# A transformer block in macaron form: the value sets cleared on another engine

## The chip, the cores and the metric

The kernel runs on one Trainium2 chip, on its 8 NeuronCores at once, each with a program of its own data and without exchange between them. A core has TensorE (PE, matmuls), VectorE (DVE), ScalarE (ACT), GpSimd (POOL) and SyncE (SP, which issues the DMAs here). The metric is the time of an execution on the device, in microseconds, which is that of the slowest core; lower is better.

## The reference

For x of shape (2, 1024, 128) the reference computes three residual steps: half a feed-forward block, attention, and half the same feed-forward block again.

```python
x = x + 0.5 * ffn(layernorm(x))
x = x + attention(layernorm(x))          # causal, 16 heads of 8, rotary positions
x = x + 0.5 * ffn(layernorm(x))
```

The feed-forward block is a mixture of depths: a router gives each token a weight, and only the 127 tokens above the 128th largest weight are worked on; the others pass through as they are.

```python
weights = x @ router_w + router_b
thr = top_k(weights, 128)[-1]            # 127 tokens lie above it
x_sel = x[chosen in order of position]
q, k, v = heads of rmsnorm(x_sel) @ wq, wk, wv, with rope on q and k
o = softmax(q k^T / sqrt(8) + mask of the chosen) v @ wo
x1 = x_sel + o
x2 = x1 + gelu(rmsnorm(x1) @ w1) @ w2
out = x2 * weight at the chosen places, x elsewhere
```

## The kernel before

Four cores share a batch entry. Each does everything up to the last feed-forward block for its 1024 tokens, and of the last block's result the 32 columns that are its own. A token block is 128 tokens, and the program names NB = 8 of them. Every engine has a program written out by hand; semaphores hold the engines together, and nothing plans the order but the text of each program and, in the attention, a string of steps (STEPS) that all engines follow.

**The first feed-forward pass, `ffn(0)`.** VectorE takes moments of the tokens (L633 to L641), GpSimd raises the variance to -1/2 (L521), VectorE forms the router's weights (L647 to L655). TensorE turns them into rows (`weight_rows`), VectorE compares each block's weights with all later ones (`compare`, L662), and TensorE adds the comparisons up to ranks (`ranks`), with filler matmuls between (`keep_warm`). With the ranks (L680) VectorE builds the slot matrix: eight compares of a row of numbers with a column of ranks, one for each token block (`slots_t`, L682, a tensor_scalar from SBUF to SBUF in 32-bit floats). For each of the eight, TensorE multiplies the block's tokens in as soon as it is there (`gather`); VectorE copies the sum of it out as the chosen tokens (`xs`, L691). TensorE turns them (L1191), ScalarE copies them out scaled, as `ht` (L935), TensorE projects them to queries and keys, and VectorE rotates these (L710 to L714). Scores, softmax, values and the hidden layer follow.

**GpSimd meanwhile.** After its constants and the two deviations it reduces the angles of the rotation (`angles`), which ScalarE turns into sines (L926) before it loads the table of the exponential with a one-column activation (`early_exp`, L930). Then GpSimd sets `ones_row`, and after it three memsets prepare the operands of the value matmuls:

```python
P.memset(vs[:].rearrange("p h w -> p (h w)"), 0.0).then_inc(vs_clear, 1)
step(P.memset(v_set[:].rearrange("p n h w -> p (n h w)"), 0.0))
P.memset(v_set[:, :, :, HD].rearrange("p n h -> p (n h)"), 1.0).then_inc(v_set_clear, 1)
```

`vs` (128 x 16 x 32, f32) holds the chosen tokens' values in the feed-forward pass, `v_set` (128 x 8 x 16 x 32, f32; the profile writes it `v`) those of the attention. Each head has 8 columns of values in a group of 32; in `v_set` the ninth is a column of ones, by which the value matmul also gives the sum of the softmax. `step` makes GpSimd wait for its own instruction. ScalarE writes the values into `vs` at L952, after a wait for `vs_clear`, and into `v_set` in `values` (L1013), after a wait for `v_set_clear`. Behind the memsets GpSimd enters its own `ffn(0)`, whose first instruction (L528) waits for VectorE's mean square of the chosen tokens.

`ones_set` (128 x 1024, bf16) is set to one by VectorE at the start of the kernel (L796), and ScalarE reads it at L983.

**The attention and the second pass, `ffn(1)`.** Between the passes stand the projections, the split of queries and keys into three bf16 parts, and eight units of scores, exponentials and values. The second pass runs the same program as the first on the same shapes up to the projections, without the angles and the memsets.

Of the kernel before, what the change touches and what calls it, by code (L numbers as in the profile page):

```python
# [10 lines left out]
BATCH, T, D, H = 2, 1024, 128, 16  # L11
SHARE = CORES // BATCH
OWN = D // SHARE
HD = D // H
NB = T // 128
# [23 lines left out]
VW = 32  # L39
# [133 lines left out]
def build(nc, x_d, masks_d, pos_d, rw_d, rb_d, fqkv_d, fwo_d, fw1_d, fw2_d, ln1_d, ln2_d,  # L173
          wqk_d, bqk_d, wv_d, bv_d, wo_d, bo_d, rope_d, invf_d, out_d):
    f32, bf16, i32 = mybir.dt.float32, mybir.dt.bfloat16, mybir.dt.int32
    ACT, ALU, AX = mybir.ActivationFunctionType, mybir.AluOpType, mybir.AxisListType

    ctx = ExitStack()
    with ctx:
        def sb(name, shape, dt=f32):  # L180
            return ctx.enter_context(nc.sbuf_tensor(name, shape, dt))

        def sem(name):
            return ctx.enter_context(nc.semaphore(name))
# [3 lines left out]
        def bank(n, lo=0, hi=512):  # L188
            return psum[:, n, lo:hi]
# [9 lines left out]
        ones_set = sb("ones_set", [128, T], bf16)  # L199
# [64 lines left out]
        vs = sb("vs", [128, H, VW])  # L264
# [17 lines left out]
        v_set = sb("v_set", [128, NB, H, VW])  # L282
# [24 lines left out]
        ident_ready, consts_ready, ones_set_ready, v_set_clear = (  # L307
            sem("ident_ready"), sem("consts_ready"), sem("ones_set_ready"), sem("v_set_clear"))
# [11 lines left out]
        qk_ps, v_chosen_ps, qk_ready, vs_ready, vs_clear = sem("qk_ps"), sem("v_chosen_ps"), sem("qk_ready"), sem("vs_ready"), sem("vs_clear")  # L320
# [37 lines left out]
        def half(t, h):  # L358
            return t[:, HB * h:HB * h + HB]
# [90 lines left out]
        def _(gp):  # L450
            P = nc.gpsimd
            step = Step(gp, pool_step)
# [77 lines left out]
            def ffn(f):  # L530
                cols = columns[f]

                root(f, 0)

                gp.wait_ge(kt_ready, f + 1)
                hs = slice(H // 2, H // 2 + HG)
                P.tensor_tensor(ktm[:, hs], kt[:].unsqueeze(1).to_broadcast([128, HG, 128]),
                                headmask[:, hs].unsqueeze(2).to_broadcast([128, HG, 128]), ALU.mult).then_inc(ktm_ready_p, 1)

                gp.wait_ge(drop_ready, f + 1)  # L540
                gp.wait_ge(xn_ready, 2 * (f + 1))
                out = base[:, :, 0:cols]
                step(P.tensor_tensor(out, xn[:, :, 0:cols], drop[:].unsqueeze(2).to_broadcast([128, NB, cols]), ALU.mult))
                P.tensor_tensor(out, out, xa[:, :, 0:cols], ALU.add).then_inc(base_ready, 1)
                root(f, 1)
# [3 lines left out]
            angles()  # L549
            P.memset(ones_row[:], 1.0)  # L550

            P.memset(vs[:].rearrange("p h w -> p (h w)"), 0.0).then_inc(vs_clear, 1)
            step(P.memset(v_set[:].rearrange("p n h w -> p (n h w)"), 0.0))
            P.memset(v_set[:, :, :, HD].rearrange("p n h -> p (n h)"), 1.0).then_inc(v_set_clear, 1)
            ffn(0)
            for h in range(2):
                deviations(2 + h, h)
# [352 lines left out]
        def _(ac):  # L910
            A = nc.scalar

            def normalised_tokens(ks, done, x):
                for k in ks:
                    last = A.activation(xn[:, k, 0:D], x[:, k], ACT.Identity, bias=nmr[:, k:k + 1], scale=rstd[:, k:k + 1])  # L915
                last.then_inc(done, 1)

            def ffn(f):
                for n in range(2):
                    h = 1 - n  # L920
                    ac.wait_ge(nmr_ready, 2 * norm_of[f] + n + 1)
                    normalised_tokens(range(HB * h, HB * h + HB), xn_ready, xa)
                if f == 0:
                    ac.wait_ge(angles_ready, 1)
                    for k in range(2):
                        A.activation(trig[:, 2 * k], red2[:, k], ACT.Sin).then_inc(trig_ready, 1)  # L926
                if f == 0:

                    ac.wait_ge(trig_ready, 2)
                    A.activation(early_exp[:], red2[:, 0, 0:1], ACT.Exp)  # L930

                ac.wait_ge(ht_ps, f + 1)
                if f == 0:
                    ac.wait_ge(loaded_f, 16 * 6)
                A.activation(ht[:], bank(6, 0, D), ACT.Copy, scale=ln1[:, 0:1]).then_inc(ht_ready, 1)  # L935

                ac.wait_ge(kt_ps, f + 1)
                A.activation(kt[:], bank(2, 0, D), ACT.Copy).then_inc(kt_ready, 1)
                ac.wait_ge(qt_ps, f + 1)
                A.activation(qt[:], bank(6, D, 2 * D), ACT.Copy, scale=SCALE).then_inc(qt_ready, 1)  # L940
                ac.wait_ge(kt_ready, f + 1)
                for h in range(H - HG, H):
                    last = A.activation(ktm[:, h], kt[:], ACT.Copy, scale=headmask[:, h:h + 1])
                last.then_inc(ktm_ready_a, 1)
                ac.wait_ge(u_ps, f + 1)
                A.activation(umask[:].rearrange("p n s -> p (n s)"), bank(5), ACT.Copy).then_inc(u_ready, 1)

                ac.wait_ge(v_chosen_ps, f + 1)
                ac.wait_ge(rs_ready, 2 * f + 1)
                if f == 0:  # L950
                    ac.wait_ge(vs_clear, 1)
                A.activation(vs[:, :, 0:HD], bank(6, 3 * D, 4 * D).rearrange("p (h c) -> p h c", h=H), ACT.Copy,  # L952
                             scale=rs[:, 0:1]).then_inc(vs_ready, 1)
                for h in range(H):
                    ac.wait_ge(mx_ready, H * f + h + 1)
                    last = A.activation(prob[:, h, 0:KEEP], sc[:, h, 0:KEEP], ACT.Exp, bias=nmx[:, h:h + 1], scale=-1.0,  # L956
                                        accum_out=prob_sum[:, h:h + 1])
                    if h % HG == HG - 1 or h == H - HG // 2 - 1:
                        last.then_inc(exp_ready, 1)

                for n in range(2):
                    at = H - HG // 2 * (2 - n)
                    ac.wait_ge(pt_ps, 5 * f + 4 + n)
                    A.activation(pt[0:KEEP, at:at + HG // 2], psum[0:KEEP, TURNED[3 + n], 0:256].rearrange("p (h k) -> p h k", k=128),
                                 ACT.Copy).then_inc(pt_ready_a, 1)

                for n in range(2):
                    ac.wait_ge(slots_ps, 2 * f + n + 1)
                    A.activation(slots[:, TH * n:TH * n + TH], bank(SLOTS[n]), ACT.Copy).then_inc(slots_ready, 1)

                ac.wait_ge(x1t_ps, f + 1)
                A.activation(x1t[:], bank(2, 0, D), ACT.Copy, scale=ln2[:, 0:1]).then_inc(x1t_ready, 1)
                for n in range(2):
                    us = slice(F // 2 * n, F // 2 * n + F // 2)
                    ac.wait_ge(hid_ps, 2 * f + n + 1)
                    A.activation(usq[:, us], bank(HIDDEN[n], 0, F // 2), ACT.Square, scale=float(np.sqrt(0.044715))).then_inc(usq_ready, 1)
                for n in range(2):
                    us = slice(F // 2 * n, F // 2 * n + F // 2)
                    ac.wait_ge(arg_ready, 2 * f + n + 1)
                    A.activation(th[:, us], usq[:, us], ACT.Tanh, scale=float(np.sqrt(2.0 / np.pi))).then_inc(tanh_ready, 1)  # L980

            ac.wait_ge(ones_set_ready, 1)
            A.activation(diagmask[:], ones_set[:], ACT.Copy, scale=0.0).then_inc(diagmask_clear, 1)  # L983
            ffn(0)


# [22 lines left out]

            def values(h):  # L1010
                ac.wait_ge(v_ps, h + 1)
                ac.wait_ge(v_set_clear, 1)
                A.activation(half(v_set, h)[:, :, :, 0:HD].rearrange("p n h w -> p (n h) w"),  # L1013
                             bank(h).rearrange("p (x w) -> p x w", w=HD), ACT.Copy).then_inc(v_ready, 1)

# [7 lines left out]
            middle(2)  # L1023
            middle(3)
            values(0)
            values(1)

            def exps(e, m):
# [33 lines left out]
            for what, u, n in PLAN:  # L1062
# [6 lines left out]
                elif what == "o_turn":  # L1069
                    turned_out(0, u)  # L1070
            turned_out(1, 0)
            ffn(1)

        @block.tensor
# [442 lines left out]
```

## Time and profile before

| What | us |
|---|---|
| three runs | 240.45, 239.89, 239.96 (median 239.96) |
| profiled execution | 240.51 |
| its span, slowest core (core 3) | 238.8 |
| spans of all cores, 0 to 7 | 236.6, 237.5, 237.5, 238.8, 236.9, 238.4, 236.2, 238.5 |
| busy on core 3: PE, DVE, ACT, POOL | 215.8, 178.4, 128.3, 68.6 |

The profile is of one execution. All views tell times from the first instruction of the core that they show; where a group of rows doesn't say which core, it is core 3, the slowest. A timeline row merges neighbouring instructions of one kind ("x8"), and its second number is the time from the start of the first to the end of the last. In brackets stands how long the engine had been idle and what released it. Matmuls of many stages share the line of one helper, L1079. The granted clock of TensorE is 1.00 or 0.50 of 2.4 GHz at any moment; a figure between is the mean of a stretch.

### The profile page before, as it was taken

How to read it: one execution, taken by the hardware profiler on the slowest of the kernel's cores; microseconds unless marked ns; L12 is line 12 of the kernel's file. 1: busy time of each engine (PE TensorE's matmuls, PEld its weight loads, DVE VectorE, ACT ScalarE, POOL GpSimd, SP SyncE). 2: the span in 40 equal slices, each digit the busy share in tenths (PEclk: the TensorE clock that was granted, in tenths of full speed). 3: DMA queues.
4: the chain of work that ended last, by engine and by line, in shares of the span. 5: the costliest groups of instructions: out<-in, count | busy, mean ns of one | idle time of the engine just before them, and what ended most of it. 6: DMA issues, size and time to landing. Idle time of an engine off the chain costs nothing.

```text
span 238.8 us, 5000 instructions; the slowest of 8 cores (236.2 to 238.8 us)
## 1 busy us (share of the span) xinstructions
PE 215.8 (90%) x1781; PEld 117.7 (49%) x1781; DVE 178.4 (75%) x599; ACT 128.3 (54%) x303; POOL 68.6 (29%) x135
## 2 busy tenths in 40 slices
PE   6576999898885999999999999999999999789995
PEld 2336967653342433424354344345445655377672
DVE  6898587464875899999979969878840188886943
ACT  3630278304450035817957858767879953205931
POOL 4884290022563104130023023014115451005000
PEclk9996799999997799999999999999999999999999
DMA  3992000000257432303101001000000000000000
GB/s 99 244 308 63 0 3 3 0 0 0 69 154 207 121 100 59 110 0 109 45 5 49 0 5 51 3 0 5 2 6 0 3 1 3 0 0 3 1 3 22
DMA packets 6774, 11.08 MB, mean 46 GB/s; under 512 B 2172, under 2 KB 4572, under 8 KB 6493
## 3 DMA queue, kind: packets, MB, share of 16 engines
q1 hardware_dynamic: 6749, 10.76, 15.1%
q8 instruction: 14, 0.23, 0.4%
q14 instruction: 11, 0.09, 0.1%
HBM read 8.86 MB, written 1.70 MB: 44 GB/s over the span
## 4 chain that ended last, share of the span: by engine, by line
PE 64%; DVE 16%; ACT 7%; DMA 4%; issue 4%; SPq 3%; POOL 2%; DVEq 0%
PE psum L1079 44%; PE psum L1395 14%; DVE parts_cmp L662 4%; ACT shared L956 4%; DVE hidden L868 3%; DMA rb<-in_rb 2%; DVE slots_t L682 2%; DMA k<-qk_parts 2%; PE psum L1167 1%; PE psum L1409 1%; DVE scr L647 1%; SPq L418 1%; POOL rstd L521 1%; SPq L397 1%; PE psum L1175 1%
## 5 line engine op out<-in xcount | busy, mean ns | idle before, releaser
L868 DVE CUSTOM_DVE_ANT_0 hidden<-psum,diagmask 128x128 bf16<-128x128 f32 (+7 forms) x128 | 89.0, 754 | 13.5 <-PE psum L1079 7.3
L1039 ACT ACTIVATE shared<-psum 128x512 f32<-128x512 f32 x108 | 56.8, 607 | 12.0 <-PE psum L1079 11.5
L1079 PE MATMUL psum<-k,q 72*128 72x512 bf16 (+1 forms) x192 | 51.6, 341 | 4.3 <-DMA k<-qk_parts 3.4
L1079 PE MATMUL psum<-q,k 75*128 75x512 bf16 (+2 forms) x192 | 46.7, 327 | 0.3 <-DVE rope_c L881 0.3
L1079 PE MATMUL psum<-ones 128*128 128x512 bf16 x121 | 36.3, 412 | 2.1 <-DVE ones L796 2.1
L1079 PEld LDWEIGHTS psum<-k,q 72*128 72x128 bf16 x192 | 15.6, 100 | 28.9 <-DVE mx L868 16.6
L1395 PE MATMUL psum<-shared,v 128*32 128x256 f32 (+1 forms) x480 | 28.6, 362 | 0.2 <-ACT rope_c L1056 0.2
L1079 PEld LDWEIGHTS psum<-q,k 75*128 75x128 bf16 x192 | 16.7, 97 | 19.8 <-ACT shared L1039 5.3
L593 POOL TENSOR_SCALAR_AFFINE_SELECT shared<-shared 128x512 f32<-128x512 f32 x24 | 14.9, 634 | 31.2 <-ACT shared L1039 30.2
L1039 ACT ACTIVATE parts_cmp<-psum 128x512 f32<-128x512 f32 x36 | 19.2, 602 | 2.8 <-PE psum L1079 2.6
L1395 PEld LDWEIGHTS psum<-shared,v 128*32 128x32 f32 x480 | 13.0, 109 | 11.7 <-issue 4.6
L1079 PEld LDWEIGHTS psum<-ones 128*128 128x128 bf16 x121 | 11.9, 105 | 12.6 <-issue 4.3
L604 POOL CAST max_of<-mx 128x16 bf16<-128x16 f32 x8 | 1.6, 196 | 48.4 <-DVE mx L868 41.5
L1050 ACT ACTIVATE shift<-psum 48x128 bf16<-48x128 f32 x8 | 2.1, 267 | 23.1 <-PE psum L1079 23.1
L662 DVE SCALAR_TENSOR_TENSOR parts_cmp<-psum,xn,later 128x512 bf16<-128x512 f32 (+7 forms) x16 | 12.0, 813 | 0.7 <-PE psum L1093 0.7
L956 ACT ACTIVATE shared<-shared,nmx 128x127 f32<-128x127 f32 x32 | 12.3, 386 | 0.1
L528 POOL TENSOR_TENSOR rs<-ms,neghalf 128x1 f32<-128x1 f32 x4 | 2.3, 564 | 32.0 <-DVE ms L668 32.0
L915 ACT ACTIVATE xn<-xa,nmr,rstd 128x128 f32<-128x128 f32 x16 | 6.5, 482 | 8.3 <-POOL nmr L523 8.3
L521 POOL TENSOR_TENSOR rstd<-veps,neghalf 128x4 f32<-128x4 f32 x6 | 6.2, 1038 | 16.2 <-DVE veps L641 16.2
L868 DVE DVE_READ_ACCUMULATOR2_ANT mx<- 128x1 f32 x128 | 10.7, 83 | 0.0
L1395 PE MATMUL psum<-parts_cmp,v 128*32 128x256 f32 (+1 forms) x160 | 10.3, 362 | 0.0
L1079 PE MATMUL psum<-xn,slots_t 128*128 128x141 f32 x32 | 6.3, 371 | 4.0 <-DVE slots_t L682 4.0
(202 smaller groups left out, 324.5 us busy)
## 6 DMA issues: line engine op xcount, KB each, us to landing
q<-qk_parts SPq DMA_DIRECT2D x24, 96.0 KB
k<-qk_parts SPq DMA_DIRECT2D x24, 96.0 KB
qk_parts<-parts_cmp SPq DMA_DIRECT2D x12, 128.0 KB, 2.4
masks<-in_masks SPq DMA_DIRECT2D x1, 1024.0 KB, 9.1
rope_c<-in_rope SPq DMA_DIRECT2D x1, 1024.0 KB
xa<-in_x SPq DMA_DIRECT2D x2, 256.0 KB, 3.0
fw<-in_fw SPq DMA_DIRECT2D x2, 256.0 KB, 6.4
fwo<-in_fwo SPq DMA_DIRECT2D x1, 256.0 KB, 5.5
```

What stands on the lines that cost most here:

```text
L397: sp.dma_start(q_set[HD * PARTS * a:HD * PARTS * (a + 1), g, h].rearrange("p j t -> p (j t)"), src.unsqueeze(1).to_broadcast([HD, PARTS, H ...
L418: sp.dma_start(qk_scr[which, h, :, :, p].rearrange("g d j t -> (g d) j t"), parts[:, which, p, cols]).then_inc(stored_parts[which][h][p], 16)
L521: P.tensor_tensor(half(rstd, h), half(veps, h), neghalf[:, 0:HB], ALU.pow).then_inc(rstd_ready, 1)
L593: last = P.affine_select(out=v, in_=v, compare_op=ALU.is_ge, fill=0.0, base=0, pattern=[[0, HG], [1, 128]], channel_multiplier=-1)
L662: V.scalar_tensor_tensor(cmp[:, CMP_AT[k]:CMP_AT[k + 1]], wrow[:, 128 * k:T], xn[:, k, AUX_W:AUX_W + 1], later[:, 0:T - 128 * k], ALU.is_l ...
L682: V.tensor_scalar(slots_t[:, k], iota_row[:], rcol[:, k:k + 1], None, ALU.is_equal).then_inc(slots_t_ready, 1)
L868: V.tensor_tensor_reduce(out=junk_v[:, x % 3, 0:n], in0=psum[:, first_bank:first_bank + (n + 511) // 512].rearrange("p a c -> p (a c)")[:, ...
L915: last = A.activation(xn[:, k, 0:D], x[:, k], ACT.Identity, bias=nmr[:, k:k + 1], scale=rstd[:, k:k + 1])
L956: last = A.activation(prob[:, h, 0:KEEP], sc[:, h, 0:KEEP], ACT.Exp, bias=nmx[:, h:h + 1], scale=-1.0, accum_out=prob_sum[:, h:h + 1])
L1039: A.activation(p_buf[e % CHUNKS_KEPT][:, n * m:n * m + n, 0:512 // n], bank(BANK_OF["st", e, m][0]).rearrange("p (j q) -> p j q", j=n), AC ...
L1079: return M.matmul(out, w, m, start=start, stop=stop)
L1395: last = M.matmul(psum[VW * j:VW * j + VW, OUTPUT_BANK, q:q + hi - lo], v_set[:, kb, HG * g + j], p_buf[e % CHUNKS_KEPT][:, j, lo:hi], sta ...
```

## The change

The three memsets leave GpSimd's program. In ScalarE's `ffn(0)`, behind `early_exp`, six activations take their place. The function is a plain copy; the zeros are ones times a scale of 0.0, the column of ones is a copy of ones. `v_set` is cleared in four pieces of two token blocks, each of which adds one to `v_set_clear`; ScalarE waits for the four before it writes the column, and the column adds the fifth. `values` waits for five instead of one.

```diff
@@ GpSimd @@
             P.memset(ones_row[:], 1.0)
 
-            P.memset(vs[:].rearrange("p h w -> p (h w)"), 0.0).then_inc(vs_clear, 1)
-            step(P.memset(v_set[:].rearrange("p n h w -> p (n h w)"), 0.0))
-            P.memset(v_set[:, :, :, HD].rearrange("p n h -> p (n h)"), 1.0).then_inc(v_set_clear, 1)
             ffn(0)
@@ ScalarE, ffn @@
                     A.activation(early_exp[:], red2[:, 0, 0:1], ACT.Exp)
 
+                    A.activation(vs[:].rearrange("p h w -> p (h w)"), ones_set[:, 0:H * VW], ACT.Copy, scale=0.0).then_inc(vs_clear, 1)
+                    for k in range(0, NB, 2):
+                        A.activation(v_set[:, k:k + 2].rearrange("p n h w -> p (n h w)"), ones_set[:], ACT.Copy,
+                                     scale=0.0).then_inc(v_set_clear, 1)
+                    ac.wait_ge(v_set_clear, NB // 2)
+                    A.activation(v_set[:, :, :, HD].rearrange("p n h -> p (n h)"), ones_set[:, 0:NB * H], ACT.Copy).then_inc(v_set_clear, 1)
+
                 ac.wait_ge(ht_ps, f + 1)
@@ ScalarE, values @@
                 ac.wait_ge(v_ps, h + 1)
-                ac.wait_ge(v_set_clear, 1)
+                ac.wait_ge(v_set_clear, NB // 2 + 1)
```

## Rows read from the trace of the kernel before

**Rows 1.** the spans of the cores and their granted clock.

```profile
core 3: 238.8 us, clock 0.970
...
core 5: 238.4 us, clock 0.968
...
core 6: 236.2 us, clock 0.971
```

**Rows 2.** the chain that ended last, core 3 (start us, us, what).

```profile
17.16 2.96 DVE slots_t L682
```

**Rows 3.** line L682 by itself, core 3 (ns min/median/max).

```profile
L682 DVE TENSOR_SCALAR slots_t<-iota_row,rcol x16: 269/282/2954, 17.2 to 210.7; 128x128 f32<-128x128 f32 x16
```

**Rows 4.** timeline of GpSimd, core 3 (start us, us, operation; idle before in brackets).

```profile
16.53 3.51 POOL L553 MEMSET v<- 128x4096 f32 x1
...
25.28 0.58 POOL L528 TENSOR_TENSOR rs<-ms,neghalf 128x1 f32<-128x1 f32 x1 [4.84 <-DVE ms L668]
```

**Rows 5.** timeline of VectorE, core 6, first feed-forward pass.

```profile
19.99 1.67 DVE L682 TENSOR_SCALAR slots_t<-iota_row,rcol 128x128 f32<-128x128 f32 x8
```

**Rows 6.** timeline of GpSimd, core 6.

```profile
16.55 3.51 POOL L553 MEMSET v<- 128x4096 f32 x1
```

**Rows 7.** timeline of VectorE, core 3, second feed-forward pass.

```profile
209.29 1.66 DVE L682 TENSOR_SCALAR slots_t<-iota_row,rcol 128x128 f32<-128x128 f32 x8
...
214.17 0.42 DVE L710 TENSOR_TENSOR hidden<-psum,aux 128x256 f32<-128x256 f32 x1
```

**Rows 8.** timeline of VectorE, core 3, first feed-forward pass.

```profile
17.16 4.20 DVE L682 TENSOR_SCALAR slots_t<-iota_row,rcol 128x128 f32<-128x128 f32 x8
...
27.02 0.42 DVE L710 TENSOR_TENSOR hidden<-psum,aux 128x256 f32<-128x256 f32 x1 [0.41 <-PE psum L1079]
```

**Rows 9.** timeline of TensorE, core 3, the gather in both passes.

```profile
20.17 4.13 PE L1079 MATMUL psum<-xn,slots_t 128*128 128x141 f32 x16 [3.32 <-DVE slots_t L682]
...
209.63 2.20 PE L1079 MATMUL psum<-xn,slots_t 128*128 128x141 f32 x16 [0.65 <-DVE slots_t L682]
```

**Rows 10.** one stretch, core 3: engine busy times in the page's order, granted clock, DMA share, GB/s.

```profile
19.50:26.30 6.80, 6.13 (x27) 6.13 (x28) 4.38 (x18) 0.37 (x1) 1.47 (x3) 0.50 0.13 23
```

**Rows 11.** timeline of ScalarE, core 3.

```profile
2.10 1.06 ACT L983 ACTIVATE diagmask<-ones 128x1024 bf16<-128x1024 bf16 x1
...
16.43 0.20 ACT L930 ACTIVATE early_exp<-red 128x1 f32<-128x1 f32 x1
...
25.83 0.37 ACT L935 ACTIVATE ht<-psum,ln 128x128 f32<-128x128 f32 x1 [9.20 <-PE psum L1191]
...
28.73 0.28 ACT L938 ACTIVATE kt<-psum 128x128 f32<-128x128 f32 x1 [2.53 <-PE psum L1199]
...
40.01 1.08 ACT L969 ACTIVATE slots<-psum 128x512 f32<-128x512 f32 x2
...
213.01 0.37 ACT L935 ACTIVATE ht<-psum,ln 128x128 f32<-128x128 f32 x1 [7.81 <-PE psum L1191]
```

**Rows 12.** DMA issues of the page, and the queue's own timeline, core 3.

```profile
fw<-in_fw SPq DMA_DIRECT2D x2, 256.0 KB, 6.4
...
8.02 1.09 SPq L371 DMA_DIRECT2D fw<-in_fw  x2
```

**Rows 13.** timeline of ScalarE, core 5.

```profile
17.20 0.20 ACT L930 ACTIVATE early_exp<-red 128x1 f32<-128x1 f32 x1
```

**Rows 14.** timeline of VectorE, core 5, first feed-forward pass.

```profile
18.94 3.20 DVE L682 TENSOR_SCALAR slots_t<-iota_row,rcol 128x128 f32<-128x128 f32 x8
...
26.76 0.42 DVE L710 TENSOR_TENSOR hidden<-psum,aux 128x256 f32<-128x256 f32 x1 [0.32 <-PE psum L1079]
```

**Rows 15.** one stretch, core 6, columns as above.

```profile
10.70:17.50 6.80, 5.73 (x33) 3.02 (x35) 6.69 (x23) 3.57 (x7) 5.38 (x17) 0.50 0.72 195
```

**Rows 16.** one stretch, core 5, columns as above.

```profile
11.60:15.00 3.40, 3.28 (x19) 1.86 (x20) 3.40 (x12) 0.87 (x1) 2.64 (x10) 0.50 0.82 272
```

**Rows 17.** line L731 by itself, core 3 (ns min/median/max).

```profile
L731 DVE CUSTOM_DVE_ANT_0 shared<-psum,msel x32: 284/285/290, 32.6 to 222.9; 128x127 f32<-128x127 f32 x32
```


## The prediction

> **What bounds the kernel now.** I read the spans of the cores first: the kernel's time is that of its slowest core, and the cores of this execution lie within 2.6 us, from 236.2 (core 6) to 238.8 (core 3) [rows 1]. The profiled execution took 240.51 us, so 240.51 - 238.8 = 1.71 us lie around the span. Next comes the chain that ended last on core 3. Most of it is matmuls that the change doesn't touch; in the stretch where GpSimd clears the value sets, though, the chain holds one VectorE instruction of 2.96 us [rows 2]. It is the first of the eight compares of L682 that build the slot matrix. The line by itself shows that this one is an exception: of its 16 instructions in the kernel the median takes 282 ns, the longest 2954 [rows 3].
>
> The timeline of GpSimd says what lies beside it. The memset of the 4096 columns of v_set runs from 16.53 to 20.04 [rows 4]; the long compare starts at 17.16 and ends at 20.11, 0.07 us behind the memset's end. Core 6 is the control that the trace brings along: there the compares start at 19.99, when its memset (16.55 to 20.06) is about done, and the eight take 1.67 us [rows 5, 6], as in the second feed-forward pass of core 3, which has no memset (1.66) [rows 7]. With the memset beside them they take 4.20 [rows 8]. So the compare isn't slowed in proportion; it stands still until the memset has ended. All eight cores show the same end: each one's first gather matmul begins about 0.1 us behind that core's memset.
>
> A second loss follows. TensorE has nothing to do while the compare is held (3.32 us idle ahead of the gather on core 3, 0.65 in the second pass), its granted clock falls to 0.50, which is 1.2 GHz, and stays there from 19.50 to 26.30 [rows 9, 10]. The gather then takes 4.13 us instead of 2.20 [rows 9].
>
> **The change, part by part.** *Removed:* three memsets on GpSimd. GpSimd itself gains nothing by it: behind them it idles 4.84 us for VectorE's mean square anyway [rows 4]. What is gained is on VectorE and TensorE. From the first compare to the rotation of the queries and keys (L710) core 3 needs 27.02 - 17.16 = 9.86 us [rows 8]; the same instructions in the second pass need 214.17 - 209.29 = 4.88 [rows 7]. If the first pass becomes like the second, 4.98 us go: 4.20 - 1.66 = 2.54 of it in the compares, the other 2.44 in the matmuls behind them, at the higher clock. Downstream I take a plain shift: on the eight cores the time from L710 of the first pass to that of the second is 186.4 to 187.2 us, whether the core came early or late (core 3: 187.15 [rows 7, 8]), so that 0.4 us at either side is what shifting can cost or give.
>
> *Added:* six activations on ScalarE, behind early_exp, which ends at 16.63 [rows 11]. ScalarE then waits 9.20 us for the transposed tokens (ht, 25.83), and this is the cover. The trace has no copy of these exact kinds; the nearest rows are 1.06 us for 1024 columns from the same ones_set, 1.08 for two copies of 512 columns to f32, and 0.28 for one of 128 [rows 11]. So vs costs 0.54, the four pieces of v_set 4 x 1.06 = 4.24, the column of ones 0.28: 5.06 us, and ScalarE is free at 21.69. Taking every instruction to overlap its neighbour by some 0.06, as the pair of 512 does, gives 4.7; doubling each for reading two-byte and writing four-byte elements gives 10.1. I take 5.06, the sum of the nearest rows.
>
> That is inside the old cover but not the new one. In the second pass ht starts 213.01 - 209.29 = 3.72 us behind the first compare [rows 7, 11]; in the first it would be due at 17.16 + 3.72 = 20.88. ScalarE comes 0.8 us too late, and L710 follows ht by 214.17 - 213.01 = 1.16: 21.69 + 1.16 = 22.85. What is late next is therefore ScalarE itself, and core 3 gains 27.02 - 22.85 = 4.17 us instead of 4.98. For short activations without a pointer operand the Trainium skill (ScalarE: Activation LUTs, What ACT_TABLE_LOAD costs) states 186 ns plus 0.833 ns a column, less about 93 ns where they follow each other; that would end the clears some 0.3 us sooner, and the gain would be 4.5 by it.
>
> The wait inside the new block (the column of ones behind the four pieces) has only ScalarE's ht behind it, and costs the end of the last piece, under 0.1. The values' wait on v_set_clear comes near 70 us, long after. That ht comes 5 us sooner asks for its weights sooner: the issues of the last two, fw, end at 9.11 and they take 6.4 to land [rows 12], 15.5, so that loads are no new wait. The clears' own first reads (ones_set) were written at the kernel's start.
>
> **Which core ends last then.** The gain differs by core. Core 5 starts its compares at 18.94, ScalarE is free there at 17.40 + 5.06 = 22.46, before ht is due (18.94 + 3.72 = 22.66), and L710 comes at 18.94 + 4.88 = 23.82 instead of 26.76: 2.94 us less [rows 13, 14], 238.4 - 2.94 = 235.5 by its span. Core 3 comes to 238.8 - 4.17 = 234.6, and the rest lie below. Core 6 gains nothing: its compares weren't held. It lost its time earlier, with TensorE at clock 0.50 from 10.70 to 17.50 while it counts ranks [rows 15]; core 5 had such a spell of half the length, 11.60 to 15.00 [rows 16]. The change reaches neither. So core 6 at 236.2 becomes the slowest, and the time would be 236.2 + 1.71 = 237.9; with only a core like 5 it would be 235.5 + 1.71 = 237.2. Which core is struck differs from execution to execution. The Trainium skill (TensorE: Matmul & The Clock Gate, What's actually happening) says that the gate watches windows that run free of the kernel's start, and this trace agrees in that the cores' spells begin at different times (10.70, 11.60, 19.50).
>
> My forecast is that in most executions some core has an early spell, of the one length or the other: 237.6, midway, which is 2.9 under the profiled execution and 2.4 under the median of the runs shown (239.96; the profiled one lies 0.55 above it, and I don't subtract that, since the cores that made it so aren't those that end last afterwards). By itself this case spans 236.8 to 238.4: either core, and 0.4 for the shift.
>
> **Rivals.**
> 1. *No early spell falls on any core.* Then core 3's kind ends last: 234.6 + 1.71 = 236.3, or 236.0 with the clears at 4.7. For it: six of eight cores had no such spell. Against: it takes only one in eight.
> 2. *ScalarE becomes the bound.* If the clears take about 9 us (1.8 times my sum), ht starts at 25.6 on core 3, as before, and core 5 (free 0.8 us later) comes out 0.8 us slower: 238.4 + 0.8 + 1.71 = 240.9, no change. For it: no row has a 1024-column write to f32. Against: 512 columns to f32 take the 0.54 that half of the 1024-column row gives. To the same end comes the doubt whether a write of ScalarE holds the compares as GpSimd's does: L731 on VectorE runs 284 to 290 ns in all its 32 instances, most of them beside ScalarE's exponentials [rows 17], which speaks against it. The Trainium skill (SBUF — State Buffer, Who interferes with whom) has the lock between VectorE and GpSimd alone and says that ScalarE waits for no one; by that rule this half of the rival falls away.
> 3. *Slower: the clock falls a second time, in a denser place.* TensorE now waits 0.8 us for ht at about 21, behind a wait of 0.65. If that lets the clock fall at 22, the spell of up to 6.8 us that was seen [rows 10, 15] lies over the projections, masks and scores, where TensorE is the chain, and costs half its length, 3.4. On core 6, which has its early loss already, that is 236.2 + 3.4 = 239.6, and the time 241.3. It decides from the point where such a spell strikes a core that also had an early one; a core like 3 would still gain 0.8. Against it: core 6 runs this stretch at full clock now, behind the same wait of 0.65, and needs no wait for ht.
>
> **How the numbers follow.** The forecast 0.60; rival 1 0.25; rival 2 0.06; rival 3 0.05; the last 0.04 for a core hit worse than core 6, up to 239.3. Under 0.3% (0.72 us) a measurement can't be told from no change. Faster are the first two cases and most of the last, 0.88; same 0.07, slower 0.05. The range runs from rival 1 with its shift, 235.9, to the forecast's upper edge and half a microsecond of a worse core, 238.9.
>
> **What would show it.** The eight compares of the first pass take 1.7 us on every core, whenever they start; the gather takes 2.2 to 2.3 and the granted clock stays at 1.00 from 17.5 to 30 on cores without an early spell; ScalarE's six activations end near 21.7, and ht starts right behind them, released by ScalarE itself and not by TensorE; L710 of core 3's kind comes at 22.4 to 22.9. The last core is one with an early spell. Compares that are still long, or a clock at 0.50 during the gather, would make the first part wrong; activations over 1.3 us each the second; a slowest core without an early spell the forecast of 237.6.

## The result

The changed kernel took 238.31 us (median of 5 executions, 237.59 to 238.91) against 240.2 for the kernel before in the same session (median of 4, 239.89 to 240.92); the ratio of the two is 0.992, with a 95% interval of 0.9901 to 0.9939. That is about 2 us, faster, and inside the forecast range; the forecast of 237.6 lies 0.7 below the median and equals the fastest of the five executions, the profiled one (237.59). Executions in which the cores of a die ran at a lower clock than the others are left out of every comparison here and below, and where spans of single cores are counted, only cores at the normal clock are.

In a later session, told below, the changed kernel took 239.69 us against 240.34, ratio 0.9956 (0.9898 to 1.0013): there its gain can't be told from none, and 239.69 lies above the forecast range, which ends at 238.9.

The spans of the cores in the profile after (columns as in [rows 1]):

```profile
core 0: 232.6 us, clock 0.993
...
core 4: 233.6 us, clock 0.985
...
core 5: 235.9 us, clock 0.976
```

In the profile before the cores ended at 236.2 to 238.8; here they end at 232.6 to 235.9. Line numbers have moved by three or four: the compares are L679, the rotation begins at L707, `ht` is L939. The line of the compares by itself, on core 5, which answers to [rows 3]:

```profile
L679 DVE TENSOR_SCALAR slots_t<-iota_row,rcol x16: 278/281/288, 19.6 to 207.7; 128x128 f32<-128x128 f32 x16
```

The longest of the 16 compares is 288 ns, where it was 2954. VectorE's timeline on core 5, as [rows 7, 8]:

```profile
19.61 1.66 DVE L679 TENSOR_SCALAR slots_t<-iota_row,rcol 128x128 f32<-128x128 f32 x8
...
24.48 0.42 DVE L707 TENSOR_TENSOR hidden<-psum,aux 128x256 f32<-128x256 f32 x1
```

From the first compare to the rotation it is 24.48 - 19.61 = 4.87 us, as in the second pass (4.88), where core 3 before had needed 9.86 and core 5 itself 7.82. TensorE's gather there, as [rows 9]:

```profile
19.95 2.20 PE L1083 MATMUL psum<-xn,slots_t 128*128 128x141 f32 x16 [0.65 <-DVE slots_t L679]
```

and the granted clock of two stretches of core 5 (engine busy times, then clock, DMA share, GB/s), as [rows 10, 15, 16]:

```profile
12.60:16.00 3.40, 3.40 (x22) 1.52 (x20) 3.40 (x11) 0.91 (x3) 2.31 (x9) 0.52 0.58 115
...
17.50:30.00 12.50, 11.66 (x95) 9.50 (x94) 9.00 (x30) 6.80 (x14) 4.04 (x3) 1.00 0.26 83
```

The gather takes 2.20 us behind 0.65 of idle time, and from 17.5 to 30 the clock is 1.00. What this core does have is the early spell, 12.6 to 16.0 at 0.52. The chain that ended last shows what stands ahead of it (start, us, what):

```profile
2.20 6.81 DMA rb<-in_rb
...
19.61 1.67 DVE slots_t L679 x8
```

The load of the router's bias, 6.81 us from its issue, is the first long piece of the chain; the compares are 1.67 of it where the first alone was 2.96 [rows 2].

On the cores whose weights came in time ScalarE is now late. Its timeline on core 4, as [rows 11]:

```profile
16.66 0.20 ACT L927 ACTIVATE early_exp<-red 128x1 f32<-128x1 f32 x1
...
16.77 0.61 ACT L929 ACTIVATE vs<-ones 128x512 f32<-128x512 bf16 x1
...
17.29 3.88 ACT L931 ACTIVATE v<-ones 128x1024 f32<-128x1024 bf16 x4
...
21.20 0.41 ACT L934 ACTIVATE v<-ones 128x128 f32<-128x128 bf16 x1
...
21.43 0.34 ACT L939 ACTIVATE ht<-psum,ln 128x128 f32<-128x128 f32 x1
```

and VectorE's there:

```profile
17.39 1.66 DVE L679 TENSOR_SCALAR slots_t<-iota_row,rcol 128x128 f32<-128x128 f32 x8
...
22.56 0.42 DVE L707 TENSOR_TENSOR hidden<-psum,aux 128x256 f32<-128x256 f32 x1 [0.26 <-PE psum L1083]
```

`ht` starts at 21.43, right behind the column of ones and released by no other engine; it would have been due at 17.39 + 3.72 = 21.11. From the compares to the rotation this core needs 22.56 - 17.39 = 5.17 us, 0.3 more than core 5. Its eight compares run wholly beside ScalarE's writes to `v` (17.29 to 21.17) and still take 1.66 us: a long write by ScalarE doesn't hold them.

### The profile page after: what moved, and what is told of

Read it like the earlier page. It is cut to its first block, busy times and chain, and to the rows that moved or that the text cites. A ratio compares the mean times of both kernels' runs of the same rounds, so it can differ in the third digit from the quotient of the medians.

```text
span 235.9 us, 5003 instructions; the slowest of 8 cores (232.6 to 235.9 us)
## 1 busy us (share of the span) xinstructions
PE 214.1 (91%) x1781; PEld 115.4 (49%) x1781; DVE 175.7 (74%) x599; ACT 133.1 (56%) x309; POOL 64.4 (27%) x132
## 4 chain that ended last, share of the span: by engine, by line
PE 65%; DVE 14%; ACT 7%; DMA 5%; issue 4%; SPq 3%; POOL 2%; DVEq 0%
PE psum L1083 44%; PE psum L1399 14%; ACT shared L960 4%; DMA rb<-in_rb 3%; DVE hidden L865 3%; DMA k<-qk_parts 2%; DVE parts_cmp L659 2%; DVE slots_t L679 1%; PE psum L1171 1%; PE psum L1413 1%; SPq L418 1%; DVE scr L644 1%; POOL rstd L521 1%; SPq L397 1%; DVE slots_t L683 1%
## 5 line engine op out<-in xcount | busy, mean ns | idle before, releaser
L1083 PE MATMUL psum<-ones 128*128 128x512 bf16 x121 | 37.5, 423 | 2.1 <-DVE ones L793 2.1
L1043 ACT ACTIVATE parts_cmp<-psum 128x512 f32<-128x512 f32 x36 | 19.3, 604 | 2.8 <-PE psum L1083 2.6
L1083 PE MATMUL psum<-shared,wqk 128*128 128x512 f32 x16 | 7.4, 603 | 2.0 <-ACT shared L996 2.0
```

The source lines that it names most:

```text
L1043: A.activation(p_buf[e % CHUNKS_KEPT][:, n * m:n * m + n, 0:512 // n], bank(BANK_OF["st", e, m][0]).rearrange("p (j q) -> p j q", j=n), AC ...
L1083: return M.matmul(out, w, m, start=start, stop=stop)
```

## The experiments

**What holds the compare.** The theory was that a memset of GpSimd and a compare of VectorE exclude each other as whole instructions, and that TensorE's clock falls after the idle time that this gives it. Four kernels took it apart.

*The clears kept on GpSimd, later.* Edit of the kernel before:

```diff
-            step(P.memset(v_set[:].rearrange("p n h w -> p (n h w)"), 0.0))
-            P.memset(v_set[:, :, :, HD].rearrange("p n h -> p (n h)"), 1.0).then_inc(v_set_clear, 1)
             ffn(0)
+            step(P.memset(v_set[:].rearrange("p n h w -> p (n h w)"), 0.0))
+            P.memset(v_set[:, :, :, HD].rearrange("p n h -> p (n h)"), 1.0).then_inc(v_set_clear, 1)
```

> The two memsets of v_set stay on GpSimd but are issued behind its first feed-forward pass, near 43 us; the memset of vs stays where it was. Theory (a memset and a compare exclude each other, then the clock falls): the eight compares take 1.7 us on every core, the gather 2.2 to 2.3, and the time falls as with the change or slightly more, 237.5 to 238.3, since ht no longer waits 0.3 us for ScalarE. Rival (the gain comes from what ScalarE does, or from GpSimd having less to do): GpSimd has the same work, ScalarE none, so the time stays at 240.2. Third possibility: the memsets now hold VectorE near 44 us instead; then its instructions there are stretched by some us and the gain is lost.

It took 239.47 us against 240.61, ratio 0.9951 (0.9926 to 0.9976): faster, but by 1.2 us, and above the 237.5 to 238.3 that I had expected. GpSimd and VectorE on core 0:

```profile
38.00 3.51 POOL L554 MEMSET v<- 128x4096 f32 x1
```

```profile
16.88 1.66 DVE L682 TENSOR_SCALAR slots_t<-iota_row,rcol 128x128 f32<-128x128 f32 x8
...
40.24 0.87 DVE L775 SCALAR_TENSOR_TENSOR hidden<-hidden,psum 128x256 f32<-128x256 f32 x2 [1.22 <-ACT hidden L976]
...
41.14 0.87 DVE L779 SCALAR_TENSOR_TENSOR hidden<-hidden,psum 128x256 f32<-128x256 f32 x2
```

The compares take 1.66 us and the gather 2.20 on all eight cores, so the mechanism is as expected, and ScalarE has no part in it. Beside the memset at 38.00 to 41.51 run VectorE's instructions of the hidden layer (0.87 for two, as in the kernel before), which it doesn't hold. Why the whole gained only 1.2 us is taken up below.

*The memset in eight pieces.*

```diff
-            step(P.memset(v_set[:].rearrange("p n h w -> p (n h w)"), 0.0))
+            for k in range(NB):
+                step(P.memset(v_set[:, k].rearrange("p h w -> p (h w)"), 0.0))
```

> The memset of v_set in the old place, in eight pieces of 512 columns (0.52 us each), one behind the other. Theory (exclusion by whole instructions): the first compare is held at most for the piece under way, 0.5 us, not 2.7; compares and pieces then take turns, so the eight compares take between 1.7 and 4.5 us, but the first is there by 17.8 on a core like 3, TensorE starts its gather then, and part of the gain comes: 238 to 239.5. Rival (the memset takes bandwidth from the compares for as long as it runs): the same bytes are written in the same time, so the compares take 4.2 and the time stays at 240.2.

239.79 us against 240.61, ratio 0.9976 (0.9951 to 1.0001): not told apart from no change as a whole, and above the 238 to 239.5 that I had expected. The cores' rows tell more. GpSimd and VectorE on core 3:

```profile
16.27 4.70 POOL L554 MEMSET v<- 128x512 f32 x8
```

```profile
17.45 2.48 DVE L683 TENSOR_SCALAR slots_t<-iota_row,rcol 128x128 f32<-128x128 f32 x8
```

The eight compares take 2.48 us instead of 4.20, though the same bytes are cleared in the same place. On all eight cores they take 2.05 to 2.61, and the longest single one is 721 ns (core 0) where the whole memset made it 2954: a compare is held for the piece under way and not for the rest. That is against the rival by which the memset takes bandwidth for as long as it runs.

The pieces themselves hardly wait. By its line alone, a piece on core 3 takes 524 ns where no compare runs beside it and 552 at most:

```profile
L554 POOL MEMSET v<- x8: 524/538/552, 16.3 to 20.4; 128x512 f32 x8
```

On core 5, where the compares start at 22.29 and meet only the last two pieces, the eight still take 4.62 us. So the 4.70 in place of 3.51 is nearly all the price of eight instructions that each wait for the one before; it is VectorE that waits, an instruction at a time.

*A compare with two inputs.* The memset stays; only the form of the compare changes.

```diff
-                    V.tensor_scalar(slots_t[:, k], iota_row[:], rcol[:, k:k + 1], None, ALU.is_equal).then_inc(slots_t_ready, 1)
+                    V.scalar_tensor_tensor(slots_t[:, k], iota_row[:], rcol[:, k:k + 1], ones_set[:, 0:128],
+                                           ALU.is_equal, ALU.mult).then_inc(slots_t_ready, 1)
```

> The memsets stay in their place; the eight compares (both passes) become scalar_tensor_tensor with a second input from SBUF, a row of ones. Theory with the Trainium skill's reason for the exclusion (SBUF — State Buffer, Who interferes with whom: only an instruction that takes VectorE's second port pair is held by a memset that only writes): the compares take about 0.27 us each, 2.2 in all, though the memset runs beside them, and cost 0.5 us more than free ones in each of the two passes; the clock doesn't fall at the gather; time 238 to 239.5. Rival (any VectorE instruction that writes SBUF is held): the first compare takes 2.7 us as before and the time is 240.2 to 241.

240.57 us against 240.61, ratio 1.0002 (0.9975 to 1.0028), above the 238 to 239.5 expected. On core 4 GpSimd, VectorE, and the line by itself:

```profile
16.47 3.51 POOL L553 MEMSET v<- 128x4096 f32 x1
```

```profile
17.91 2.19 DVE L682 SCALAR_TENSOR_TENSOR slots_t<-iota_row,rcol,ones 128x128 f32<-128x128 f32 x8
```

```profile
L682 DVE SCALAR_TENSOR_TENSOR slots_t<-iota_row,rcol,ones x16: 346/347/353, 17.9 to 207.4; 128x128 f32<-128x128 f32 x16
```

Seven of the eight compares lie inside the memset (16.47 to 19.98), the last one starts inside it, and none is held: 346 to 353 ns in both passes, with the memset or without. So not every VectorE instruction that writes SBUF is held, and the form of the compare decides. The Trainium skill (SBUF — State Buffer, Who interferes with whom) gives the reason: a tensor_scalar may use VectorE's second port pair, which it shares with GpSimd, while an instruction with two SBUF inputs contends only with a GpSimd instruction that reads. The run agrees in the times; it doesn't show the ports. Nor does it tell the second input from the other kind of instruction, which came with it. The form costs 2.19 - 1.66 = 0.53 us in each of the two passes. Why the whole gained nothing isn't shown: the median core did gain (the table below), and the slowest ones in the profile are cores 0 and 1 (238.3 and 238.5), whose bias, the router's last load, took 7.8 and 7.6 us to land.

*The change with a memset put back.* Two memsets of the old lengths, which clear a part of the tile for the queries and serve nothing, stand in GpSimd's old place in the changed kernel.

```diff
             P.memset(ones_row[:], 1.0)
+            P.memset(q_set[:, 0, 0, 0], 0.0)
+            step(P.memset(q_set[:, 1].rearrange("p a b c -> p (a b c)"), 0.0))
```

> The changed kernel, and in GpSimd's old place two memsets of the same length (512 and 4096 columns) that clear a part of the tile for the queries, which is filled much later; their result is not used. Theory: the loss comes back whole although ScalarE does the clearing: first compare 2 to 3 us, clock 0.50 over the gather, time 240 to 240.7. Rival (the gain lies in moving the clears to ScalarE or in what they wrote): time stays at 238.3.

240.12 us against 240.61, ratio 0.9987 (0.9968 to 1.0005): the gain is gone, as expected, though the changed kernel itself didn't run beside it. GpSimd, VectorE and TensorE on core 6, whose bias came early (5.0 us):

```profile
16.70 3.51 POOL L552 MEMSET q<- 128x4096 bf16 x1
```

```profile
17.03 4.49 DVE L681 TENSOR_SCALAR slots_t<-iota_row,rcol 128x128 f32<-128x128 f32 x8
```

```profile
20.34 3.86 PE L1085 MATMUL psum<-xn,slots_t 128*128 128x141 f32 x16 [3.62 <-DVE slots_t L681]
```

So the loss came back whole on the three cores with an early bias (compares 4.20 to 4.49 us, gather 3.69 to 3.86). On the other five, with bias landings of 6.0 to 7.5 us, the compares took 1.66 to 2.84 and the gather 2.20, which the expectation hadn't said.

**What the clock has in it.** Fourteen filler matmuls behind the ranks, in the kernel before:

```diff
                     last.then_inc(rank_ps, 1)
+                    if f == 0:
+                        keep_warm(14, 7)
```

> The kernel before, with 14 filler matmuls (0.215 us each, 3.0 in all) behind the ranks of the first pass, so that TensorE is busy while the compares are held. Theory: the memset still holds the first compare (2.5 to 3 us on a core whose router's weights come early), but the clock stays at 1.00 and the gather takes 2.2 to 2.3 instead of 3.7 to 4.1, so that from the first compare to the rotation such a core needs 7.2 to 7.8 us instead of 9.9. A core that wasn't held loses up to 2.4, since its gather stands behind the fillers. In all 239.5 to 242. Rival (the slow gather is another effect of the memset, not of the idle time): the gather stays at 3.7 to 4.1.

239.96 us against 240.45, ratio 0.9958 (0.9932 to 0.9985). TensorE, VectorE and the clock on core 3, in which the compares start at 17.16, as in the profile before:

```profile
16.70 3.18 PE L1079 MATMUL psum<-ones 128*128 128x512 bf16 x14
...
20.16 2.20 PE L1079 MATMUL psum<-xn,slots_t 128*128 128x141 f32 x16 [0.27 <-DVE slots_t L682]
```

```profile
17.16 4.20 DVE L682 TENSOR_SCALAR slots_t<-iota_row,rcol 128x128 f32<-128x128 f32 x8
...
24.57 0.42 DVE L710 TENSOR_TENSOR hidden<-psum,aux 128x256 f32<-128x256 f32 x1
```

```profile
17.00:26.00 9.00, 8.66 (x56) 6.25 (x55) 8.25 (x24) 0.37 (x1) 3.96 (x3) 1.00 0.23 68
```

The compares are held as before (4.20), yet the gather takes 2.20 at clock 1.00, and the rotation comes 24.57 - 17.16 = 7.41 us behind the first compare instead of 9.86. The clock's part of the loss on such a core is therefore 2.45 us, the held compare's 2.53; the prediction had 2.44 and 2.54. A core that isn't held loses by the fillers: on core 5, whose bias landed 6.3 us after its issue, the rotation comes 26.68 - 19.97 = 6.71 behind the first compare, not 4.88.

**The dose.** A second memset behind the first, in the kernel before:

```diff
             step(P.memset(v_set[:].rearrange("p n h w -> p (n h w)"), 0.0))
+            step(P.memset(q_set[:, 1].rearrange("p a b c -> p (a b c)"), 0.0))
```

> The kernel before with a second memset of 4096 columns right behind the first (a part of the tile for the queries, filled much later). Theory: VectorE may slip in compares between the two, but the second memset holds it again, so the eight compares last 2 to 7 us on every core, those with late weights too, which one memset spares; time 241.5 to 244.5. Rival (the memset's end and the compare's end only coincide): 240.2 to 240.6, compares 4.2 at most.

244.34 us against 240.45, ratio 1.0155 (1.0134 to 1.0176): slower. GpSimd and VectorE on core 3:

```profile
16.60 3.51 POOL L553 MEMSET v<- 128x4096 f32 x1
...
20.17 3.54 POOL L554 MEMSET q<- 128x4096 bf16 x1
```

```profile
17.23 7.42 DVE L683 TENSOR_SCALAR slots_t<-iota_row,rcol 128x128 f32<-128x128 f32 x8
```

The eight compares last 7.42 us there and 4.87 to 7.95 on the eight cores: on core 3 the second memset adds 7.42 - 4.20 = 3.22, nearly its own length.

**Why only 2 us show.** A core's gain of 3 to 4 us became 2 in the kernel's time, 0.7 in the later session, and 1.2 with the memsets behind the pass. My reading was that the slowest core before is one whose weights came early and was held, and the slowest core afterwards one whose weights came late, which the memset had spared. The spans of the cores show that most cores gain far more than the time does:

| Kernel | cores | median us | from, to |
|---|---|---|---|
| before | 276 | 237.55 | 235.1, 239.6 |
| changed | 40 | 234.1 | 232.1, 237.2 |
| before, later session | 132 | 237.4 | 235.1, 239.5 |
| changed, later session | 98 | 234.2 | 232.5, 238.6 |
| changed, with an idle memset | 92 | 237.3 | 235.1, 239.4 |
| before, with fillers | 102 | 235.9 | 234.4, 239.3 |
| memset behind the pass | 96 | 235.1 | 232.2, 239.3 |
| memset in pieces | 94 | 235.6 | 233.1, 239.7 |
| compare with two inputs | 92 | 235.9 | 232.7, 241.1 |

In the later session, where both kernels ran on one chip, the median core gains 237.4 - 234.2 = 3.2 us, the slowest less. The profiles show which cores are slow afterwards. With the change the three whose bias took longest from issue to landing, cores 1, 3 and 5 (6.2, 6.4 and 6.8 us), end last, at 235.1, 235.2 and 235.9; the other five (3.8 to 5.4) end at 232.6 to 234.3. With the memset behind the pass it is cores 4, 7 and 6 (8.5, 8.7 and 8.2 us) that end last, at 238.5, 238.0 and 237.5, and core 0, whose bias took 4.9, ends at 233.1. The bias of core 7 there (the load's size, and us from issue to landing):

```profile
rb<-in_rb SPq DMA_DIRECT2D x1, 0.5 KB, 8.7
```

So I tried to bring the router's loads forward: both ahead of the tokens, in the changed kernel and in the kernel before.

```diff
+            load(loaded_r, (rb[:], rb_d.partition_broadcast(128)), (rw[:], rw_d.partition_broadcast(128)))
             for h in (1, 0):
                 load(loaded_x[h], (half(xa, h), half(x_d, h)))
-            load(loaded_r, (rw[:], rw_d.partition_broadcast(128)), (rb[:], rb_d.partition_broadcast(128)))
```

> The changed kernel with the router's two loads issued ahead of the tokens instead of behind them (about 1.9 us sooner, the tokens about 0.95 later). Theory: with the memsets gone the slowest core is the one whose router's weights land last, with the early clock spell that goes with it; with the weights there when the products begin, every core has its router's weights by 8.8 to 9.8, the spread between the cores shrinks to below 2.5 us and the time falls to 235 to 236.8. Rival (the slowest core is set later, in the attention): time 237.8 to 238.6 as with the change alone.

> The kernel before with the same reordering of loads. Theory: now no core escapes the memset by being late; all eight compare at about 17 to 17.5 and are held; slowest span 237.5 to 238.5, time 239.2 to 240.2, so that the gap between this kernel and the changed one with the same reordering is 3 to 4.2 us, where without it the change brings 2. Rival (late cores have nothing to do with how little of the 4.2 us shows): the gap stays at 2.

Both expectations failed: ratios to the kernel before 1.0025 (0.999 to 1.0059) for the changed kernel and 1.0092 (1.0069 to 1.0115) for the other, so that the gap between the two stayed near 1.6 us. Two loads of core 7 in the first of them:

```profile
xa<-in_x SPq DMA_DIRECT2D x2, 256.0 KB, 7.9
...
rb<-in_rb SPq DMA_DIRECT2D x1, 0.5 KB, 2.5
```

The bias lands in 2.5 us, but the tokens now take 7.9 from their issue instead of the 2.9 to 3.8 of the profile before: on this core, behind the weights' broadcast, they are later than the bias ever was there. The cores start their compares at 19.3 to 23.8. That fits a time that follows the last of the early loads; the experiment doesn't test the gap with early weights, which it didn't bring.

**Without the wait for the bias.** Three kernels ran beside the changed one on one chip. All three count the router's two loads by separate semaphores, so that the products wait for the weights alone; the first is the kernel with the memsets behind the pass, the others the changed one. The bias's semaphore is that of the output's store, whose last wait goes up from 16 to 32 (not shown):

```diff
-            load(loaded_r, (rw[:], rw_d.partition_broadcast(128)), (rb[:], rb_d.partition_broadcast(128)))
+            load(loaded_r, (rw[:], rw_d.partition_broadcast(128)))
+            load(stored, (rb[:], rb_d.partition_broadcast(128)))
...
-            ve.wait_ge(loaded_r, 16 * 2)
+            ve.wait_ge(loaded_r, 16)
             for n in range(2):
                 products(1 - n, xa)
+                if n == 0:
+                    ve.wait_ge(stored, 16)
                 router(0, n, 1 - n)
```

The last one also issues the masks behind the weights:

```diff
-            load(loaded_m, (masks[:], masks_d))
             load(loaded_f, (ln1[:], ln1_d), (ln2[:], ln2_d), (fqkv[:], fqkv_d), (fwo[:], fwo_d), (fw1[:], fw1_d), (fw2[:], fw2_d))
+            load(loaded_m, (masks[:], masks_d))
```

> The changed kernel itself, beside the next three on one chip, so that they can be compared with it. Theory: what the change brings hangs on how late the router's bias lands on the latest core; with landings of 6 to 7 us after the issue 238 to 238.6, with 8 to 9 us as in the run with the memsets behind the pass 239 to 240.

> v_set's memsets behind GpSimd's first pass, and the router's two loads counted by two semaphores, so that the products wait for the weights alone and only the addition behind the first four products waits for the bias. Theory: on the core that ends last the bias lands 1 to 3 us behind the weights, the first four products (1.2 us) then lie in that time, and such a core comes 1.0 to 1.2 us sooner: 1 us below the changed kernel. Against the next kernel it has GpSimd's clears instead of ScalarE's: the slowest core isn't held by ScalarE in either, so the two agree within 0.4.

> The changed kernel with the two semaphores alone. Theory: the slowest core's first feed-forward pass begins 1.0 to 1.2 us sooner, time 0.8 to 1.2 below the changed kernel. Rival (the slowest core is set by the clock spell ahead of the ranks, which comes from idle time that stays, or later in the kernel): within 0.4 of the changed kernel.

> As the last one, with the 1 MB load of the masks issued behind the feed-forward weights instead of ahead of them. Theory (the bias is late because large loads of all eight cores stand beside it): the bias lands within 5 us everywhere, the slowest core's weights come by 9, time 235.5 to 237. Rival (the bias's own 128 small pieces are slow, whatever stands beside them): as the kernel with the split wait. If the masks come too late for the masks' matmuls near 20 us, the time rises instead.

The changed kernel by itself gained less than in the first session: seven executions of each, 239.69 us against 240.34. In five of the seven its slowest core ended at 237.4 to 238.6; how late the bias was on those cores isn't known, as none of the seven was profiled.

The ratios to the kernel before are 0.9956 (0.9898 to 1.0013) for the changed kernel, 0.9876 (0.9809 to 0.9942) for the clears behind the pass with the split wait (two executions, both 237.26), 0.9888 (0.9828 to 0.9948) for the change with the split wait (five, median 237.23; a sixth took 240.05 and isn't in the ratio, and with it the median would be 238.5). The intervals overlap, and the split wait isn't shown to make the kernel faster.

On a core it does what it was meant to. Core 3 of the change with the split wait has a bias of 6.8 us, as core 5 of the changed kernel had, and weights that took 4.5 us against 4.9; it starts its compares at 18.35, where core 5 started them at 19.61:

```profile
rb<-in_rb SPq DMA_DIRECT2D x1, 0.5 KB, 6.8
```

```profile
18.35 1.66 DVE L680 TENSOR_SCALAR slots_t<-iota_row,rcol 128x128 f32<-128x128 f32 x8
```

That is 19.61 - 18.35 = 1.3 us sooner, and the other kernel with the split wait agrees: its cores 6 and 0, with a bias of 7.2 and 7.4 us, start theirs at 17.89 and 18.14. So the wait for the bias does hold late cores back. The slowest core of the change with the split wait is another one, core 4 (238.0), whose weights took 8.1 us.

The median spans of the cores are 234.2 for the changed kernel, 234.1 with the split wait, 233.5 with the clears behind the pass; the last difference fits with ScalarE, which holds `ht` only where it does the clears. How much that can be is shown by core 1 of the change with the split wait, where the positions landed late (7.2 us) and with them the sines and everything behind them on ScalarE:

```profile
17.31 0.20 ACT L930 ACTIVATE early_exp<-red 128x1 f32<-128x1 f32 x1
...
22.08 0.34 ACT L942 ACTIVATE ht<-psum,ln 128x128 f32<-128x128 f32 x1
```

The clears begin behind 17.51 there, `ht` at 22.08, though it would have been due at 20.49.

With the masks behind the weights one execution can be compared, of 236.09 us. The spans of two of its cores, the slowest and the fastest, and the bias of core 4, the latest:

```profile
core 2: 234.4 us, clock 0.985
...
core 4: 233.0 us, clock 0.993
```

```profile
rb<-in_rb SPq DMA_DIRECT2D x1, 0.5 KB, 5.5
```

The bias landed within 4.0 to 5.5 us on all eight cores, no core had a late start, and the eight spans lie within 1.4 us. That is the picture expected, in one execution. In three of the five others a core ended at 235.6 to 236.7, so late cores still occur, and as a faster kernel it isn't proved.

## Why the prediction was right

- *The held compare.* Right in place and size: 2.54 us forecast, 2.53 by the fillers' run. The control taken from the trace before, a core that came late and wasn't held, was worth as much as an experiment. Two of its readings were too simple. Not one compare of core 3 was held but two: the next one, which starts 0.2 us later, took 2820 ns beside the 2954. And the gather begins 0.13 to 0.14 us behind the memset on seven cores only; on core 6 it is 0.27, and there no compare was held.
- *The clock behind it.* Right: 2.44 forecast, 2.45 measured, and the clock stays at 1.00 over the gather. That the cores' spells begin at different times bears out less than the prediction says: TensorE's waits ahead of them lie at different times too.
- *ScalarE's clears.* The mechanism was right, the size a little too large: 5.06 us forecast, and 21.43 - 16.77 = 4.66 on core 4, as four pieces take 3.88 and not 4.24: back to back they overlap. By the Trainium skill (ScalarE: Activation LUTs, What ACT_TABLE_LOAD costs) one piece takes 186 ns and 0.833 for each of 1024 columns, an estimate of 1.04 us; the trace has 1.042. With its overlap of 93 ns the clears would have come out 0.4 us below the sum, an estimate again, and not the 0.3 of the prediction; they came out 0.4 below. `ht` was late by 0.3 to 0.9 us on five cores, against 0.8 forecast for one. That this delay grows with late positions was not foreseen.
- *The plain shift downstream.* Right in the mean: from the first rotation to the second a core needs 186.7 us with the change, and needed 186.8 before. Single cores lie between 185.7 and 187.4, where the trace before had 186.4 to 187.2, so the 0.4 allowed at either side was somewhat short.
- *Which core ends last.* Right in kind, a core with an early spell, but mis-sized, and the time is inside the forecast's own case (236.8 to 238.4) by 0.1 us, which is partly luck. I took the midpoint of two early spells seen in one execution. The profiled execution gave 237.59, as core 5 had such a spell and nothing worse; in the other four the slowest core ended at 236.5 to 237.2, beyond core 6's 236.2, and in the later session at up to 238.6. The term that was short, by what the profiles show, is how late the bias can land: 6.2 us in the trace before, 6.8 in the one after, 8.7 in later sessions. For the unprofiled executions that cause is argued. The kernel before hides such a core behind the held ones, so its own spread of 3 runs (0.6 us) says nothing of it.
- *The rivals.* The three with a name didn't come in the first session. ScalarE's clears took 4.66 us and not 9, and its writes don't hold the compares. The slower one, a second fall of the clock behind `ht`, would have shown between 17.5 and 30 on a core with an early spell; it is 1.00 there on all eight cores. What did come near is the last case, a core hit worse than core 6, which had only 0.04: the later session's median of 239.69 lies even beyond its 239.3.

## What to carry to other kernels

A long memset on GpSimd is not free because GpSimd is idle: look for a VectorE instruction beside it whose duration is ten times its median and whose end is the memset's end. Moving the memset or giving VectorE's instruction another form removes the hold, and cutting the memset shortens it; moving it within GpSimd's own program needs no other engine, and the other form had a price in every pass. When most cores gain but the time is the slowest core's, ask which core will be slowest afterwards, and what its loss hangs on; here it went with the landing of a load of half a kilobyte. A gain that is 3 us on the median core can then be 2 us in one session and hidden in the noise of another.

## What the runs showed of the hardware

- A VectorE tensor_scalar of 128 columns that meets a memset of 4096 columns shows as an instruction of 2954 ns, and the next one as 2820 beside it, not as idle time; with pieces of 512 the longest was 721 ns on core 0. VectorE waits for the memset under way; GpSimd's pieces took 524 ns alone and at most 552 beside compares on core 3.
- The same compare as a scalar_tensor_tensor with a second SBUF input isn't held by the memset (346 to 353 ns on core 4).
- ScalarE's writes of 1024 columns don't hold the tensor_scalar: eight compares beside them took 1.66 us (core 4 with the change).
- A broadcast of half a kilobyte to 128 partitions took from 3.8 to 8.7 us to land when issued behind the tokens, and the tokens took 4.7 to 9.1 instead of 2.8 to 3.8 when issued behind the broadcasts of the router.
- With 3 us of idle time filled by matmuls ahead of it, the gather of core 3 ran at clock 1.00 in 2.20 us instead of 4.13 at 0.50, with nothing else changed.
